# Query, key and value projections of two attention layers: inputs laid out by feature, separate PSUM banks, double buffers, regrouped stores and table loads

## The diff under test

The host hands over the context as `ctx_t` (feature by token, step by step) and the weights of both layers as one array with features on partitions; the transposes of the context and of the layer 1 weights are gone. q has PSUM banks 4 and 5, k has 2 and 3. Context input, its f16 parts, and the outputs q, k and v have two buffers. For layer 0 the reordering of q's tokens moves from its eviction to the PSUM write of x's transposes. One DMA stores both parts and halves of q (or k) of a sequence: 2 DMAs in place of 4 a step for each. The load of a ninth, unused context step and its transposes, and the ninth set of x transposes, are gone. Loops are unrolled. Of the loads that stood behind step 0 the 12 writes of the value table remain there; the 32 loads of key tables come 8 at a time behind steps 1, 2, 3 and 5, the 4 loads of value tables behind step 6, and the first loads of attention behind step 4.

```diff
-        q1_dr = [dram(f"q1_dr{i}", [B, H * DH, S], F16) for i in (HI, LO)]
-        k_dr = [dram(f"k_dr{i}", [B, H * DH, S], F16) for i in (HI, LO)]
+        q_parts, k_parts = (dram(f"{name}_dr", [B, 2, H * DH, S], F16) for name in ("q", "k"))
+        q1_dr, k_dr = ([x[:, i] for i in (HI, LO)] for x in (q_parts, k_parts))
...
+            XT, KB, QB, VB = 0, 2, 4, 6
...
+            def load_context(sp, t, s):
+                sp.dma_start(t["cin"][s % 2][:, :, :], a["ctx_t"][:, s]).then_inc(ctx_loaded[s % 2], 16)
...
+                load_context(sp, t, 1)
+                for s in range(NS):
+                    if s + 2 < NS:
+                        sp.wait_ge(ct_lo, s + 1)
+                        load_context(sp, t, s + 2)
                     sp.wait_ge(q_out, s + 1)
-                    for hh in range(2):
-                        for i in (HI, LO):
-                            sp.dma_start(q1_t[i][:, hh, bass.ds(2 * s, 2), :],
-                                         t["qs"][i][:, hh, :].rearrange("p (b s) -> p b s", b=2)
-                                         ).then_inc(q_stored, 16)
...
+                    for b in range(2):
+                        sp.dma_start(q_parts[2 * s + b].rearrange("i (t p) s -> p (i t) s", p=P),
+                                     t["qs"][s % 2][:, :, :, b * S:(b + 1) * S].rearrange("p i t s -> p (i t) s")
+                                     ).then_inc(q_stored[s % 2], 16)
...
+                    if between is not None:
+                        between(s)
...
+                            if biased:
+
+                                half = psum[:, XT + kt, j // 2 * S:(j // 2 + 1) * S].rearrange("p (i g) -> p g i", i=IN)
+                                out_ = half[:, j % 2 * (P // IN):(j % 2 + 1) * (P // IN), :]
+                            else:
+                                out_ = psum[:, XT + kt, j * P:(j + 1) * P]
+                            ins = nc.tensor.transpose(out_, t["xn"][:, j, kt * P:(kt + 1) * P], ident[:, :])
...
-                    pe.wait_ge(ctx_loaded, 16 * n)
-                    for kt in range(KT):
-                        for j in range(TS):
-                            ins = nc.tensor.transpose(psum[:, 2 + kt, j * P:(j + 1) * P],
-                                                      t["cin"][:, j, kt * P:(kt + 1) * P], ident[:, :])
-                    ins.then_inc(ct_ps, 1)
...
+                for s in range(NS):
+                    ct = t["ct"][s % 2]
+                    pe.wait_ge(xt_lo, s + 1)
+                    if s >= 1:
+                        pe.wait_ge(q_hi, s)
+                    feature_major(0, t["xt"], QB).then_inc(q_ps, 1)
...
+                    if s + 1 < NS:
+                        transposes(s + 1)
+                    if s >= 1:
+                        pe.wait_ge(k_hi, s)
+                    feature_major(1, ct, KB).then_inc(k_ps, 1)
...
+                for s in range(NS):
+                    if s + 1 < NS:
+                        high_context(s + 1)
+                    queries(s)
+                    if s + 1 < NS:
+                        high_x(s + 1)
+                    keys(s)
...
+                for s in range(NS):
+                    low_part(q_hi, s, t["qo"], t["qs"], q_out)
+                    values(s)
+                    if s + 1 < NS:
+                        low_x(s + 1)
+                    if s + 2 < NS:
+                        norm(s + 2)
+                    if s + 1 < NS:
+                        low_context(s + 1)
+                    low_part(k_hi, s, t["ko"], t["ks"], k_out)
...
-            proj0[1](sp, proj0_t, lambda: rel_sync(sp, rel_t), lambda: first0[2](sp, first0_t))
+            def tables(s):
+                if s == 0:
+                    rel_sync[0](sp, rel_t)
+                elif s in (1, 2, 3):
+                    rel_sync[1](sp, rel_t, (s - 1) // 2, (s - 1) % 2)
+                elif s == 4:
+                    proj0[8](sp)
+                    first0[2](sp, first0_t)
+                elif s == 5:
+                    rel_sync[1](sp, rel_t, 1, 1)
+                elif s == 6:
+                    rel_sync[2](sp, rel_t)
```

More of the change, by code:

```diff
@@ L166, in norm_stats, with projections @@
             return vector, scalar
-        def projections(n, wq_ap, wk_ap, wv_ap, bq_ap=None, bk_ap=None, bv_ap=None, pk_ap=None):
+        def projections(n, w_ap, bq_ap=None, bk_ap=None, bv_ap=None, pk_ap=None):
             biased = bq_ap is not None
-            xn_ready, ctx_loaded, w_loaded = sem("xn_ready"), sem("ctx_loaded"), sem("w_loaded")
-            xt_ps, ct_ps, xt_sb, ct_sb = sem("xt_ps"), sem("ct_ps"), sem("xt_sb"), sem("ct_sb")
+            w_loaded, w_hi, w_lo, b_loaded = sem("w_loaded"), sem("w_hi"), sem("w_lo"), sem("b_loaded")
+            bq_scaled, bias_set, pv_ends = sem("bq_scaled"), sem("bias_set"), sem("pos_v_ends_loaded")
+            ctx_loaded = [sem(f"ctx_loaded_{i}") for i in range(2)]
+            xn_ready, xt_ps, xt_hi, xt_lo = sem("xn_ready"), sem("xt_ps"), sem("xt_hi"), sem("xt_lo")
+            ct_hi, ct_lo = sem("ct_hi"), sem("ct_lo")
@@ L180, in projections @@
[L180 to L183, removed]
+            q_stored, k_stored, v_stored = ([sem(f"{x}_stored_{i}") for i in range(2)] for x in "qkv")
+            n_b = 3 + H
+            XT, KB, QB, VB = 0, 2, 4, 6
             def alloc(stack):
                 t = {}
-                for name, shape in (("w_raw", [P, 3, KT, D]), ("bqk", [P, 2, 2]),
-                                    ("bv", [P, D]), ("xn", [P, TS, D]), ("cin", [P, TS, D]),
-                                    ("qo", [P, 2, SC]), ("ko", [P, 2, SC]), ("vo", [P, TS, D])):
+                for name, shape in (("w_raw", [P, 3, KT, D]), ("bqk", [P, 2, 2]), ("bv", [P, D]), ("xn", [P, TS, D]),
+                                    ("qo", [P, 2, SC]), ("ko", [P, 2, SC])):
@@ L190, in alloc @@
                     t[name] = sb(f"{name}{n}", shape, stack=stack)
-                for name, shape in (("w", [P, 3, KT, D]), ("xt", [P, KT, SC]), ("ct", [P, KT, SC])):
+                for name, shape in (("w", [P, 3, KT, D]), ("xt", [P, KT, SC])):
                     t[name] = [sb(f"{name}{n}_{i}", shape, F16, stack=stack) for i in (HI, LO)]
+                t["cin"] = [sb(f"cin{n}_{i}", [P, KT, SC], stack=stack) for i in range(2)]
+                t["ct"] = [[sb(f"ct{n}_{i}_{part}", [P, KT, SC], F16, stack=stack) for part in (HI, LO)] for i in range(2)]
@@ L193, in alloc @@
+                t["vo"] = [sb(f"vo{n}_{i}", [P, TS, D], stack=stack) for i in range(2)]
+                t["qs"] = [sb(f"q_parts{n}_{i}", [P, 2, 2, SC], F16, stack=stack) for i in range(2)]
+                t["ks"] = [sb(f"k_parts{n}_{i}", [P, 2, 2, SC], F16, stack=stack) for i in range(2)]
                 if biased:
@@ new lines, in sync_first, with sync @@
+                sp.dma_start(t["w_raw"][:, :, :, :], w_ap).then_inc(w_loaded, 16)
+                load_context(sp, t, 0)
+            def sync(sp, t, between=None):
+                v_t = v_dr.rearrange("(t p) d -> p t d", p=P)
+                load_context(sp, t, 1)
[3 more added lines that the diff above has]
+                        load_context(sp, t, s + 2)
+                    sp.wait_ge(q_out, s + 1)
+                    for b in range(2):
+                        sp.dma_start(q_parts[2 * s + b].rearrange("i (t p) s -> p (i t) s", p=P),
+                                     t["qs"][s % 2][:, :, :, b * S:(b + 1) * S].rearrange("p i t s -> p (i t) s")
+                                     ).then_inc(q_stored[s % 2], 16)
+                    sp.wait_ge(v_out, s + 1)
+                    sp.dma_start(v_t[:, s * TS:(s + 1) * TS, :], t["vo"][s % 2][:, :, :]).then_inc(v_stored[s % 2], 16)
+                    sp.wait_ge(k_out, s + 1)
+                    for b in range(2):
+                        sp.dma_start(k_parts[2 * s + b].rearrange("i (t p) s -> p (i t) s", p=P),
+                                     t["ks"][s % 2][:, :, :, b * S:(b + 1) * S].rearrange("p i t s -> p (i t) s")
+                                     ).then_inc(k_stored[s % 2], 16)
+                    if between is not None:
+                        between(s)
+                for i in range(2):
+                    sp.wait_ge(q_stored[i], 16 * NS)
+                    sp.wait_ge(k_stored[i], 16 * NS)
+                    sp.wait_ge(v_stored[i], 8 * NS)
@@ L267, in tensor, with first_stored, feature_major @@
+            def first_stored(sp):
+                sp.wait_ge(q_stored[0], 32)
+                sp.wait_ge(k_stored[0], 32)
+                sp.wait_ge(v_stored[0], 16)
             def tensor(pe, t):
-                def feature_major(which, src):
+                def feature_major(which, src, b0):
                     for hh in range(2):
@@ L286, in tensor, with transposes @@
-                pe.wait_ge(w_sb_done, 1)
-                def transposes(n):
-                    pe.wait_ge(xn_ready, n)
+                def transposes(s):
```

(172 more changed lines are left out.)

154 lines of the change are left out of this document (5 added, 149 removed).

## What the kernel has to compute

```python
# layer 0: 16 heads of 16, relative position tables pos_k and pos_v
q = einsum('bsh,nhd->bnsd', layernorm(x), Wq) + bq
k = einsum('bsh,nhd->bnsd', ctx, Wk) + bk
v = einsum('bsh,nhd->bnsd', ctx, Wv) + bv
x = x + attention(q, k, v, pos_k, pos_v) @ W_fc + b_fc
x = x + quantised_ffn(layernorm(x))
# layer 1
Q = layernorm(x) @ Wq.T;  K = ctx @ Wk.T;  V = ctx @ Wv.T
x = x + masked_attention(Q, K, V) @ Wout.T
x = x + experts(layernorm(x))
```

## Where the time went without the edit

| what | value |
|---|---|
| median time | 2576.81 us |
| profiled execution: time, span | 2582.1 us, 2580.3 us |
| busy: PE, DVE, ACT, POOL | 76%, 64%, 51%, 31% |
| granted clock of TensorE, mean | 0.899 |
| projections 0, first matmuls of q start | 45.6 us |
| 63 to 112 us: PE busy, granted clock | 8.39 of 49 us, 0.57 |
| 112 to 215 us: PE, ACT, DVE busy | 67.65, 64.14, 55.70 of 103 us |
| 112 to 215 us: granted clock, DMA share, GB/s | 0.90, 0.40, 118 |
| projections 0, q of step 0 to q of step 1 | 45.6 to 112.6 us in the chain of waits |
| first q product of projections 1 | 1399.64 us |
| last store of k of projections 1 | issued 1508.70 us |
| 1400 to 1500 us: PE, DVE, ACT busy | 79.40, 52.98, 44.43 of 100 us |
| 1400 to 1500 us: granted clock, DMA share, GB/s | 0.94, 0.49, 152 |

### One profiled run, no edit

One profiled execution on the slowest core, in us unless ns is written; L12 is line 12 of the kernel. 1 busy time (PEld: TensorE's weight loads), 2 busy tenths in 40 slices (PEclk: granted clock), 3 DMA queues, 4 the chain that ended last, 5 costly groups with the idle time before them and its releaser, 6 DMA issues.

```text
span 2580.3 us, 75399 instructions
## 1 busy us (share of the span) xinstructions
PE 1966.8 (76%) x28615; PEld 1521.0 (59%) x28615; DVE 1639.2 (64%) x3935; ACT 1327.1 (51%) x3412; POOL 809.7 (31%) x651
## 2 busy tenths in 40 slices
PE   2264789888988956866775758788785849899995
PEld 1133678777877844322264435555553847799984
DVE  6165678777877847486776559989897442233344
ACT  2264456555655633485642459999994312233331
POOL 2001445444534550054700001111111328433367
PEclk9686899999999977988987979999998679999998
DMA  3343222222222114000002452322321324244455
GB/s 117 107 123 100 73 48 46 46 47 49 45 47 47 32 29 149 0 0 0 0 0 61 154 106 34 44 37 33 48 33 51 118 51 119 76 91 91 91 109 153
DMA packets 357182, 168.31 MB, mean 65 GB/s; under 512 B 198199, under 2 KB 352065, under 8 KB 356929
## 3 DMA queue, kind: packets, MB, share of 16 engines
q1 hardware_dynamic: 349004, 147.54, 25.2%
q0 software_dynamic: 6144, 16.79, 2.3%
q10 hardware_dynamic: 1780, 0.17, 0.1%
HBM read 82.82 MB, written 62.46 MB: 56 GB/s over the span
## 4 chain that ended last, share of the span: by engine, by line
PE 41%; issue 15%; POOL 13%; DVE 13%; ACT 11%; DMA 3%; SPq 3%; DVEq 1%; POOLq 1%; ACTq 0%
PE psum L2035 7%; PE psum L784 5%; PE psum L768 5%; ACT weights L1190 4%; PE psum L796 3%; PE psum L2047 3%; PE psum L273 3%; PE psum L1425 3%; PE psum L1481 3%; POOL xs_dr L1929 2%; PE psum L826 2%; POOL job_yg L1938 2%; POOL fw_raw L1404 2%; POOL xh L1946 2%; POOL gated L1396 2%
## 5 line engine op out<-in xcount | busy, mean ns | idle before, releaser
L719 POOL TENSOR_TENSOR weights<-weights,recip 128x1024 f32<-128x1024 f32 x128 | 242.7, 1896 | 357.5 <-DVE recip L908 357.5
L872 ACT ACTIVATE weights_t<-psum 128x512 f16<-128x512 f32 x256 | 139.8, 595 | 277.0 <-PE psum L796 277.0
L1190 ACT ACTIVATE weights<-masked_scores,negmax 128x256 f32<-128x256 f32 x512 | 253.8, 505 | 22.9 <-DVE negmax L1237 22.9
L862 ACT ACTIVATE weights<-psum,negmax 128x256 f32<-128x256 f32 x512 | 236.6, 487 | 26.3 <-DVE negmax L902 26.3
L902 DVE TENSOR_REDUCE negmax<-psum 128x4 f32<-128x1024 f32 x128 | 156.5, 1223 | 124.8 <-PE psum L784 124.8
L1121 PE MATMUL psum<-ident,weights 128*128 128x128 f32 x1024 | 158.7, 289 | 56.6 <-DVE weights_t L1249 55.3
L768 PE MATMUL psum<-k_pairs,q_blocks 96*32 96x256 f16 x4096 | 153.9, 292 | 56.7 <-issue 44.0
L1231 DVE CUSTOM_DVE_ANT_0 masked_scores<-psum,mask_kept 128x256 f32<-128x256 f32 x512 | 185.4, 418 | 11.5 <-PE psum L1111 10.7
L1425 PE MATMUL psum<-xq_t,wu_t 128*128 x576 | 141.9, 403 | 64.2 <-DVE amax_new L1681 48.3
L2035 PE MATMUL psum<-job_xt,xwg 128*128 128x256 f16 (+1 forms) x1278 | 177.0, 275 | 18.0 <-DMA job_xt<-x_parts 10.0
L1946 POOL TENSOR_TENSOR xh<-xh,xh 128x512 f16<-128x512 f32 (+1 forms) x142 | 128.6, 915 | 187.8 <-ACT xh L2092 186.6
(11 more groups left out here) (293 smaller groups left out, 4334.5 us busy)
## 6 DMA issues: line engine op xcount, KB each, us to landing
xs_dr<-zeros SPq DMA_DIRECT2D x6, 1664.0 KB, 14.7
y_dr<-job_y SPq DMA_DIRECT2D x39, 256.0 KB, 2.5
cin<-in_ctx SPq DMA_DIRECT2D x18, 512.0 KB, 4.0
q_dr<-q_part SPq DMA_DIRECT2D x64, 128.0 KB, 1.9
v_dr<-vo SPq DMA_DIRECT2D x16, 512.0 KB, 2.9
k_dr<-k_part SPq DMA_DIRECT2D x64, 128.0 KB, 1.9
v_b<-v_dr SPq DMA_DIRECT2D x32, 256.0 KB, 3.2
q_blocks<-q_dr SPq DMA_DIRECT2D x96, 64.0 KB, 2.3
```

The lines of the kernel that those rows point to most:

```text
L719: nc.gpsimd.tensor_tensor(t["w"][n % NW][:, :, :], t["w"][n % NW][:, :, :], t["recip"][:, n % 2, :].unsqueeze(2).broadcast_to((P, GC, S)), ...
L862: ins = nc.scalar.activation(t["w"][n % NW][:, g, :], psum[:, (n % 2) * 2 + g // 2, (g % 2) * S:(g % 2 + 1) * S], ACT.Exp, bias=t["negmax" ...
L1190: ins = nc.scalar.activation(t["w"][n % NW][:, g, :], src, ACT.Exp, bias=t["negmax"][:, n % 2, g:g + 1], accum_out=t["sums"][bb][:, g, col ...
```

## Timing with the edit

Change in run time: -4.5%.

The changed kernel takes 2462.93 us (median of 4 runs, 2456.22 to 2463.93) against 2576.65 us before (4 runs): 113.7 us less, ratio 0.955 with a 95% interval of 0.953 to 0.957. The forecast was 2452 us, with a range of 2430 to 2485 us.

The account below looks back on a forecast made before the run. It took TensorE (8.7 us) or ScalarE (8.8 us) to bound layer 0's steps after the change, TensorE layer 1's. Savings of 95 and 33 us, together 128, less 3 for DMA traffic, gave 2452 us; range 2430 to 2485 us.

Parts of the forecast that it names:

- What bounds a step before: Projections 0 (layer 0): a steady 17.1 us step runs over q's reordered eviction, two of 2.63 us, and the VectorE pass behind.
- What bounds layer 0 afterwards: Projections 0: larger of TensorE's 8.7 us and ScalarE's 8.8 us, 10 us a step with hand-offs; seven steps save 50 us.
- Layer 1 afterwards: Projections 1: TensorE's 8.7 us bounds a step at 9.2 us, from 13.4 us; eight steps save 33 us.
- The stall behind step 0 before: Projections 0: context load waited behind tables; step 0 to step 1 took 67 us, 50 over a steady step.
- Stalls afterwards: Projections 0: 43 of 50 us regained, SyncE falling behind at steps 0 and 4; another 7 us taken off for stalls.
- The tail: End of projections 0: the last, unused context load held up the last k by 9 us, saved by dropping it.
- The sum: Both projection stages: about 95 us saved in projections 0 and 33 us in projections 1, together 128 us.
- The 3 us taken off for denser DMA traffic: Whole kernel: denser DMA traffic was to cost 3 us of the 128 us saved.
- The way to a slower kernel: Layer 0: x's strided PSUM transposes cost several times as much, TensorE's clock stays near 0.57; about 2600 us, chance 0.02.

## Afterwards

### Why the forecast held, and which terms were off

The kernel became 113.7 us faster, 2576.65 to 2462.93. **The main cause is the second input buffer of the context, which takes its load out of the loop of a step.** With one buffer put back and all else kept, the kernel took 2551.96 us, so 89.0 us of the gain came back: 54.4 us in the first projection stage (layer 0) and 37.7 in the second (layer 1), by the traces. Before the change the load was on the chain of waits in layer 0 in the stall behind step 0 and at the stage's end, in layer 1 in four steps. The 89.0 us are somewhat more than the buffer alone brought, since in that kernel VectorE frees it later in a step than TensorE's transposes did before the change: layer 1 was 3.8 us longer than before the change. The other parts matter less each: q's reordered eviction put back costs 33.4 us, q and k in the same PSUM banks 23.6 us, all tables behind step 0 21.7 us. These sum to 167.7 us, more than the gain, because the loops overlap: each part put back brings its own loop back. In layer 1 the single buffer costs 37.7 us and the shared banks 21.0, together 58.7, where the whole change gave 33.9. The reverse shows it as well. In the kernel before, the context load moved up and nothing else gave 24.6 us; in the traces 19.8 us of it lie in layer 0 and none in layer 1.

Point by point:

- *What bounds a step before.* That a steady step of layer 0 (17.1 us) runs over the reordered eviction of q was right. The kernel before, chain of waits:

```profile
157.63 4.66 ACT q_part L350 x2
...
164.36 2.61 DVE q_part L417
```

  With that order put back at the eviction, the changed kernel's steps are about 18 us, with two evictions at 4.65 us and VectorE's strided pass at 2.60 on the chain. For layer 1 the forecast named no bound before; it was two loops of nearly one length, the context's load and the shared banks. The load stands in the chain of waits of the kernel before, between two k products:

```profile
1440.18 0.37 SPq L247
...
1442.66 3.77 DMA cin<-in_ctx
```

  From 1465.8 us on, the chain of the same kernel runs through the shared banks, at 13.6 us a step. With the load moved up the stage stayed as long (125.5 against 125.0 us).
- *What bounds layer 0 afterwards: missed.* The forecast had the larger of TensorE's 8.7 us and ScalarE's 8.8 us, with hand-offs 10 us a step. The steps without a stall took 10.8 us in the mean, but TensorE was busy for only 77.74 of 113 us of the stage and ScalarE for 56.33: by the traces SyncE's issues held most of it and the loaded DMA engines some 3 us of its end, as told under the stalls and the tail.
- *Layer 1 afterwards.* Forecast: TensorE bounds it at 9.2 us a step, 33 us saved. Measured: 8.67 us a step, rows of TensorE without a gap, 33.9 us saved.
- *The stall behind step 0 before: mis-sized.* The forecast took 112.6 us for the q product of step 1, as the table ahead of it did, and so a stall of 50 us. The product at 112.4 us is the k product of step 1. The kernel before, timeline:

```profile
54.52 2.76 PE L273 MATMUL psum<-ct,w 128*128 128x512 f16 x12 [1.72 <-ACT q_part L350]
61.38 5.15 PE L273 MATMUL psum<-xt,w 128*128 128x512 f16 x12 [4.09 <-DVE xt L404]
100.86 0.42 SPq L235 DMA_DIRECT2D cin<-in_ctx  x1
112.39 3.57 PE L273 MATMUL psum<-ct,w 128*128 128x512 f16 x12
119.17 2.75 PE L273 MATMUL psum<-xt,w 128*128 128x512 f16 x12 [3.21 <-ACT k_part L343]
```

  Products that read `xt` are q's, those that read `ct` are k's; the chain of waits names only the line, which both share. From step 1 to step 2 there are 57.8 us, so 40.7 over a step of 17.1. The first to the last q product took 157.8 us, and the forecast worked from about 170.
- *Stalls afterwards: under-sized.* The forecast allowed 14 us (7 of the 50 not regained, and 7 more). ScalarE waited 28.2 us for contexts; two steps took 18.7 and 19.4 us, the others 9.9 to 11.7. First to last q product: 92.2 us against 84 forecast. The forecast saw SyncE fall behind at two steps, not that it would issue almost without a pause: it waited for only 11.7 of the 92 us from 59 to 151 us. The timeline has 114 issues in that stretch, so 80.3 / 114 = 0.70 us each. With the context loads moved ahead of the tables ScalarE's waits fell to 11.3 us and the q products took 14.3 us less from first to last, but the time behind the last of them grew by 10.3 us, so the stage shrank by only 4.0 in the traces, and the kernel's time is not told apart. The same number of issues in a worse order, all tables behind step 0, cost 25.1 us and let SyncE wait for 41.6 of 117 us. That fewer or shorter issues would shorten the stage is argued from this; no run had fewer. Nor is it separated how far an issue is long because the DMA engines are loaded (their share was 0.61 over the stage).
- *The tail: over-delivered.* Forecast 9 us from the dropped ninth load. From the last q product to the end of the stage it was 36.1 us before and 20.9 after, 15.2 less, although the last store of k, issued behind the value tables (four of 768 KB), took 5.35 us to land. From 141 to 151 us the DMA engines were busy without a gap (share 1.00). With all tables behind step 0 their share at the end was 0.50, that store landed in 2.81 us and the tail was 18.1 us, 2.8 shorter: so much the tables cost there. With the context loads ahead of the tables, the share was 0.99 and the tail 31.2 us. How much of the 15.2 us the dropped load gave by itself wasn't measured.
- *The sum.* Layer 0: 82.2 us against 95 forecast; of the miss, 12 us are the misread stall and the steps beside it, 8 the stalls afterwards, less 6 in the tail and 1.4 at the start. Layer 1: 33.9 against 33. Together 116 against 128. The 3 us taken off for denser DMA traffic come from no row, and no run shows them as a term: behind the projection stages the kernels took 1068.3 and 1068.5 us.
- *The way to a slower kernel.* x's transposes write PSUM in strides of 32 elements in layer 0 and contiguously in layer 1. A matmul of them took 292 ns in both, and 289 in layer 0 of the kernel before, where the writes were contiguous. So they did not become slower. The Trainium skill, SBUF — State Buffer, section "Door 1: The DMA port swizzle", says that "any non-contiguous PSUM access pattern significantly slows down matmuls"; for these f32 transposes the trace disagrees, and the measurement decides.
- *The early load.* The Trainium skill, DMA: Bandwidth & Descriptors, section "Rules for kernel authors", advises to issue a transfer early and to wait for it late. By that rule the runs agree where a buffer is free for it (89.0 us with the second buffer), and they show the limit: with the second buffer there, moving the load further ahead in a queue that hardly ever waits gave 4.0 us in the trace.

What stays open: what the regrouped stores, the dropped transposes of the context, the double output buffers and the unrolled loops gave, as none was undone by itself; the 4.0 us by which the stretch between the two projection stages is shorter; and why some q products behind a pause of about 2.2 us ran at the lower clock and others not.

### What to carry over

When several loops of a step have nearly the same length, undoing or adding one part tells little of its worth alone: list every loop (input buffer, output buffer, PSUM bank) with its length from the trace, and expect the time of the second longest. Add up the issues of the queue that carries loads, stores and tables together, at the length that the trace shows for each kind; when it waits for hardly anything, reordering it gains little (4.0 us here). Look at the DMA share at the end of the stage too: a large load placed there holds up the last store. Before a time in the chain of waits is taken for a stage's mark, look up in the timeline which tile the instruction reads.

### What the hardware showed

- A strided PSUM write by the transposes cost nothing (292 ns in both layouts), while the same reordering in an SBUF write cost ScalarE 2628 against 699 ns for 128x512, and VectorE 2506 ns for 128x512 against 1225 ns for twice the elements.
- An issue on SyncE has no single price: k's stores held it 0.37 to 1.61 us each (median 0.82) in layer 0 after the change, most loads of attention in the kernel before 0.45 us, and a table write with a repeated source up to 2.1 us.
- The same 512 KB context load landed after 9.73 us behind four value tables of 768 KB in layer 0 of the kernel before, and after 3.77 us in a step of its layer 1.
- After an idle time of 2.2 us TensorE's next twelve matmuls ran at a granted clock of 0.62 in the kernel before with its load moved up (median 616 ns each against 379), in all steps but the first; the pause cost 1.7 us beyond its length. The changed kernel has no such pauses in layer 1.
